# Recount of doubtful rows in a top-32 attention: two branches and an engine loop instead of one branched body

## The chip, the cores and the metric

The kernel runs on one core of one Trainium2 chip. The metric is the time in device microseconds (us) of one execution; before the change the median of three runs is 27915.87 us (27902.57 to 27918.69). The profiled execution is one further run.

## The reference, cut to what matters

The input is 8 images of 64 channels at 56 x 56. A deformable convolution, two layers of sparse self-attention over the 3136 tokens of each image, and a small mixture of experts follow each other. The part at issue is the attention: for each of 8 images and 8 heads, every token keeps only its 32 highest scores.

```python
scores = jnp.einsum('bhqd,bhkd->bhqk', q, kk) * scale
vals, idx = jax.lax.top_k(scores, k)          # k = 32, of 3136 keys
w = jax.nn.softmax(vals, axis=-1)
vg = jnp.take_along_axis(v[:, :, None, :, :], idx[..., None], axis=3)
out = jnp.einsum('bhqk,bhqkd->bhqd', w, vg)
```

It is done twice (two layers), so for 2 x 64 heads.

## The kernel before

`heads` (L668) runs a loop of 8 passes in each layer (L700); one pass is one call of `attend` (L120) for 8 heads. There are thus 16 passes, and each is 200 **tiles**: a head's 3136 query rows are 24 tiles of 128 rows and one of 64.

For each tile TensorE (`scores`, L288) makes the scores of its rows against all keys in four pieces, c = 0 to 3, of two, two, two and one blocks of 448 keys. ScalarE (`keep`, L425) copies each piece from PSUM into one of eight slots of the ring `S`. VectorE (`part_top`, L517) takes the eight largest of each of 28 chunks of 112 keys, k = 0 to 27, one MAX8 instruction a chunk (L521). Between these, after each odd k, it does one of the ten steps of the tile before (`candidates`, L528): the steps find an estimate of the 32nd highest score from the chunks' best (L540 to L553, the last of them signals `found`), and the tenth, at k = 19, marks in `VI` the rows for which the estimate may be wrong (`doubt`, L557). GpSimd (`mask`, L239) and ScalarE (L436) compare the scores with the estimate and leave masks; TensorE adds a large negative number through the masks (L348), ScalarE takes the exponentials (`exps`, L451), TensorE multiplies with the values (L384).

**The check of a group.** Tiles are checked in groups: five groups g of four tiles and a last group of five. TensorE sums the marks of a group with one small matmul (`flag`, L305), which stands in its program ahead of piece `FLAG_AT[g]` of the tile that comes `LATE[g]` tiles (three; two for the last group) after the group's last; it waits for the marks. In VectorE's work on that same tile, `collect` (L567) moves the sums into `FI` ahead of chunk `COLLECT_AT[g]`, together with their maximum in column 31. Ahead of chunk `CHECK_AT[g]` comes `check` (L575): it loads the maximum into a register (L579) and branches (L580). If no row is marked, the branch jumps over the whole body. If one is, then for each tile of the group its own sum is loaded and branched on (L582, L583); for a marked tile `recount` (L590) counts on all 3136 scores how many reach the estimate, and takes the highest count of the rows; this count is loaded (L585) and branched on (L586); where it is over 32, `search` (L602) finds the 32nd score exactly, by three passes of MATCH_REPLACE8 and MAX8 over 3136 scores, and makes the masks anew. The body is written out for each tile of each of the 48 groups of a pass.

The first MAX8 behind the check signals `s_free` (L526). ScalarE's `keep` waits for it before it writes the first piece of the tile that takes the slot of the group's first tile, eight tiles on. A check in tile T frees the slots from the one that tile T + 2 takes, so ScalarE may write nothing of tile T + 2 until VectorE is through with it. TensorE's `fill` waits for `s_free` too.

The order of each engine's work is written out by hand in `works` (TensorE and ScalarE: pieces of scores and units of values, interleaved) and in the loop at L621 (VectorE). Three pairs of PSUM banks stand between TensorE and ScalarE.

The lines that the change touches are the constants at L79 to L81, `check`, `recount`, their calls at L627 to L631 and L641, and two small buffers in `attend_memory`.

Of the kernel before, what the change touches and what calls it, by code (L numbers as in the profile page):

```python
# [4 lines left out]
F32 = mybir.dt.float32  # L5
BF16 = mybir.dt.bfloat16
FP8 = mybir.dt.float8e4
U8 = mybir.dt.uint8
I32 = mybir.dt.int32
ALU = mybir.AluOpType  # L10
ACT = mybir.ActivationFunctionType
AX = mybir.AxisListType

BATCH, CH, HGT, WID = 8, 64, 56, 56
TOK = HGT * WID
# [6 lines left out]
NT = -(-TOK // 128)  # L22
TOKP = NT * 128
TOPK = 32
# [4 lines left out]
def tile_rows(t):  # L29

    return min(128, TOK - 128 * (t % NT))
# [33 lines left out]
RING = 8  # L65
# [10 lines left out]
PENDING = 4  # L76
CHECKS = [range(4 * g, 4 * g + 4) for g in range(5)] + [range(20, NT)]
LATE = [3] * 5 + [2]
FLAG_AT = [2] * 5 + [3]  # L79
COLLECT_AT = [14] * 5 + [18]  # L80
CHECK_AT = [24] * 5 + [26]  # L81
BEHIND = 3
HOLD = 3
PAIRS_ = 3
# [35 lines left out]
def attend(nc, m, base, n):  # L120
# [4 lines left out]
    with semaphores(nc, *names) as sems, nc.Block() as block:  # L125
# [12 lines left out]
        SLOTS = NA if n else NE  # L138
        DELAY = HOLD if n else 0
        first_unit = [next(e for e, (s, _) in enumerate(units) if s == k) for k in range(len(sets))] + [NE]  # L140
        batch = [sum(batch_ends(sets[s][1], p) for s, p in units[:e]) for e in range(NE + 1)]

# [22 lines left out]
        def side(i):  # L165
            return i % 2

        def slot(t):
            return t % RING

        def by_pool(tile):
            return tile < TILES - EDGE

        def mask_at(tile):
            return m.Z[:, tile % MASKS, :]

        def last_mask_at(tile):
            return m.ZA[:, tile % MASKS, :]
# [6 lines left out]
        def masks_made(engine, tile):  # L185
            engine.wait_ge(z_act, tile + 1)
            if by_pool(tile):
                engine.wait_ge(z_pool, tile + 1)
            else:
                engine.wait_ge(z_pool, TILES - EDGE)  # L190
                engine.wait_ge(z_dve, tile + 1 - (TILES - EDGE))
# [90 lines left out]
        def _(pe):  # L282
# [5 lines left out]
            def scores(a):  # L288
                tile, c = divmod(a, AP)
                i, t = divmod(tile, NT)  # L290
                for k in range(len(CHECKS)):
                    before = tile - LATE[k] - CHECKS[k][-1]
                    if c == FLAG_AT[k] and before >= 0 and before % NT == 0:
                        flag(before // NT, k)
# [10 lines left out]
            def flag(i, k):  # L305

                at = slice(CHECKS[k][0], CHECKS[k][-1] + 1)
                pe.wait_ge(viol, NT * i + CHECKS[k][-1] + 1)
                pe.matmul(flags[:, at], m.ones[:, 0:1], m.VI[:, at], start=True, stop=True).then_inc(flag_mm, 1)
# [197 lines left out]
        def _(dve):  # L507
# [9 lines left out]
            def part_top(tile, k, checked=False):  # L517
                rows = tile_rows(tile % NT)
                if k == 0 or piece_of(k) > piece_of(k - 1):
                    dve.wait_ge(a_ev, AP * tile + piece_of(k) + 1)  # L520
                ins = dve.max(m.C[0:rows, tile % 2, TOP_AT + k:RANKED:CHUNKS],  # L521
                              m.S[0:rows, slot(tile), CHUNK * k:CHUNK * k + CHUNK])
                if k == CHUNKS - 1:
                    ins.then_inc(tops, 1)
                if checked:
                    ins.then_inc(s_free, 1)  # L526
# [40 lines left out]
            def collect(i, g):  # L567

                done = len(CHECKS) * i + g + 1
                at = slice(CHECKS[g][0], CHECKS[g][-1] + 1)  # L570
                dve.wait_ge(flag_mm, done)
                dve.tensor_copy(m.FI[32:33, at], flags[:, at]).then_inc(flag_in, 1)
                dve.tensor_reduce(m.FI[32:33, 31:32], flags[:, at], AX.X, ALU.max).then_inc(flag_in, 1)

            def check(i, g):  # L575

                checked = CHECKS[g]
                dve.wait_ge(flag_in, 2 * (len(CHECKS) * i + g + 1))
                flagged = nc.vector.value_load(m.FI[32:33, 31:32], min_val=0, max_val=128)  # L579
                with nc.vector.If(flagged > 0):  # L580
                    for t in checked:
                        n_t = nc.vector.value_load(m.FI[32:33, t:t + 1], min_val=0, max_val=128)  # L582
                        with nc.vector.If(n_t > 0):  # L583
                            recount(i, t)
                            most = nc.vector.value_load(m.NI[0:1, 0:1], min_val=0, max_val=TOK)  # L585
                            with nc.vector.If(most > TOPK):  # L586
                                masks_made(dve, NT * i + t)
                                search(i, t)

            def recount(i, t):  # L590
                rows = tile_rows(t)
                dve.drain()
                dve.tensor_scalar(m.J[0:rows, :], m.S[0:rows, slot(NT * i + t), :], m.M8[0:rows, side(i), t, 31:32], None,
                                  ALU.is_ge, ALU.add, accum_out=m.N[0:rows, 0:1])
                dve.drain()
                for q in range(0, rows, 32):
                    dve.transpose(m.NT[0:32, q:q + 32], m.N[q:q + 32, 0:32])
                dve.drain()
                dve.tensor_reduce(m.NI[0:1, 0:1], m.NT[0:1, 0:rows], AX.X, ALU.max)
                dve.drain()  # L600

            def search(i, t):  # L602
                rows = tile_rows(t)
                S = m.S[0:rows, slot(NT * i + t), :]
                M8 = m.M8[0:rows, side(i), t, :]
                dve.drain()

                for r in range(1, 4):
                    dve.match_replace(S, M8[:, 8 * r - 8:8 * r], S, LOW)
                    dve.drain()  # L610
                    dve.max(M8[:, 8 * r:8 * r + 8], S)
                    dve.drain()
                Z, ZA = mask_at(NT * i + t)[0:rows, :], last_mask_at(NT * i + t)[0:rows, :]
                dve.tensor_scalar(Z, S[:, 0:SPLIT], M8[:, 31:32], None, ALU.is_lt, saturate=False)
                dve.tensor_scalar(ZA, S[:, SPLIT:TOK], M8[:, 31:32], None, ALU.is_lt, saturate=False)
                dve.drain()
                dve.scalar_tensor_tensor(Z, S[:, 0:SPLIT], LOW, Z, ALU.is_gt, ALU.mult, saturate=False)
                dve.scalar_tensor_tensor(ZA, S[:, SPLIT:TOK], LOW, ZA, ALU.is_gt, ALU.mult, saturate=False)
                dve.drain()

            for tile in range(TILES):  # L621
                steps = candidates(tile - 1) if tile else []
                for k in range(CHUNKS):
                    checked = False
                    for g in range(len(CHECKS)):
                        before = tile - LATE[g] - CHECKS[g][-1]
                        if k == COLLECT_AT[g] and before >= 0 and before % NT == 0:  # L627
                            collect(before // NT, g)
                        if k == CHECK_AT[g] and before >= 0 and before % NT == 0:
                            check(before // NT, g)  # L630
                            checked = True  # L631
                    part_top(tile, k, checked)
                    if k % 2 == 1 and steps:
                        steps.pop(0)()
                for remaining in steps:
                    remaining()
            if n:
                for remaining in candidates(TILES - 1):
                    remaining()
                collect(n - 1, len(CHECKS) - 1)  # L640
                check(n - 1, len(CHECKS) - 1)  # L641
                dve.drain().then_inc(s_free, 1)


# [12 lines left out]
def attend_memory(nc, ctx, m):  # L657
    for name, shape, dt in (
            ("Q", [128, 2, TOK], BF16), ("K", [128, 2, TOK], BF16), ("V9", [128, NT * (HD + 1)], F32),
            ("V1", [128, 2, NT, 32], F32), ("S", [128, RING, TOK], F32), ("Z", [128, MASKS, SPLIT], FP8), ("ZA", [128, MASKS, TOK - SPLIT], BF16),  # L660
            ("W", [128, 4, 2, QW], F32), ("O4", [128, QW], F32), ("OS", [HD + 1, 2, QW], F32),
            ("C", [128, 2, RANKED], F32), ("C8", [128, NT], F32), ("M8", [128, 2, NT, 32], F32),
            ("VI", [128, NT], F32), ("J", [128, TOK], U8), ("N", [128, 32], F32), ("NT", [32, 128], F32), ("NI", [1, 1], I32), ("FI", [33, 32], I32), ("P", [128, 2, 3, 4], BF16), ("R", [128, 2, 4], F32),
            ("NEG", [128, 128], BF16), ("identb", [128, 128], BF16)):
        m[name] = ctx.enter_context(nc.sbuf_tensor(name, shape, dt))

# [1659 lines left out]
```

## Time and profile before

| | |
|---|---|
| median of three runs | 27915.87 us |
| the profiled execution | 27903.66 us |
| its span, first to last instruction | 27901.9 us |
| mean granted TensorE clock | 0.955 of full speed |
| instructions | 613843 |

How to read the views. A row of the page's first part gives each engine's busy time, its share of the span and the instruction count. A group's row gives line, engine, operation, what it writes and reads, shapes and count, then busy us and mean ns of one, then the idle time of the engine just before them and what ended it. A row of the waits reads: engine, what it was about to do, who ended the wait, us in total, times, longest us. "issue" means that no semaphore ended the wait: the engine's sequencer had not yet issued the instruction. A row of the timeline gives start and duration in us, then the work, merged where equal instructions follow each other, and in square brackets the idle time before it. A row of the windows gives a stretch, its length, each engine's busy us with instruction counts, the granted clock, the DMA share and GB/s. A row of one source line gives the durations in ns (shortest, median, longest) and the times of the first and last; an engine with a q is its sequencer, which does waits, register work and branches while the engine goes on with what is queued.

### The profile page before, as it was taken

The page shows a single profiled execution, that of the slowest core. Times are in us where ns is not written, and L with a number is a line of the kernel's source. Part 1 is how long each engine was busy: PE and PEld are TensorE (multiplying, and loading weights), DVE is VectorE, ACT ScalarE, POOL GpSimd, SP SyncE. Part 2 cuts the span into 40 slices and gives each one's busy share as a digit, 9 for nine tenths or more (in the row PEclk, how much of TensorE's full clock was granted, in tenths as well). Part 3 has the DMA queues.
Part 4 walks back from the last instruction along what each step waited for, and adds up shares of the span by engine and source line. Part 5 has one row for each costly group of instructions (what it writes and reads, how often), then busy time and mean ns, then how long its engine had stood idle before and what let it go on. Part 6 is the DMA issues. An engine that isn't in the chain of part 4 may idle for free. (4 is left out here: it accounts for less than half of the span.)

```text
span 27901.9 us, 613843 instructions
## 1 busy us (share of the span) xinstructions
PE 24099.2 (86%) x191088; PEld 10911.1 (39%) x191089; DVE 25206.7 (90%) x142022; ACT 23366.7 (84%) x31097; POOL 21435.1 (77%) x8698
## 2 busy tenths in 40 slices
PE   6879898989889898888759889898889898989858
PEld 4634343434334343333334334343334343434322
DVE  7979999999999999999779999999999999999975
ACT  2269999989899899999639899999999999989923
POOL 0059898989889898888519889898889898979800
PEclk8989999999999999999969999999999999999979
DMA  1010000000000000000110000000000000000020
GB/s 54 16 71 7 7 7 6 7 7 6 6 7 7 6 7 7 6 7 7 34 59 7 6 7 6 7 7 7 6 7 7 7 7 6 7 7 6 7 71 36
DMA packets 125925, 385.98 MB, mean 14 GB/s; under 512 B 25012, under 2 KB 83396, under 8 KB 110088
## 3 DMA queue, kind: packets, MB, share of 16 engines
q1 hardware_dynamic: 119016, 323.80, 3.5%
q8 instruction: 1545, 25.31, 0.4%
q14 instruction: 2932, 24.02, 0.3%
q10 hardware_dynamic: 2432, 12.85, 0.1%
HBM read 207.58 MB, written 129.00 MB: 12 GB/s over the span
## 5 line engine op out<-in xcount | busy, mean ns | idle before, releaser
L245 POOL TENSOR_SCALAR Z<-S,M 128x2432 uint8<-128x2432 f32 (+1 forms) x3136 | 20128.0, 6426 | 2038.0 <-PE banks L348 1666.0
L521 DVE MAX8 C<-S 128x8 f32<-128x112 f32 x89600 | 19362.3, 284 | 1134.2 <-issue 557.4
L433 ACT COPY S<-banks 128x896 f32<-128x896 f32 (+1 forms) x12800 | 10291.6, 820 | 689.4 <-issue 479.0
L463 ACT ACTIVATE W<-banks 128x1024 f32<-128x1024 f32 (+1 forms) x9524 | 9777.5, 1027 | 665.2 <-PE banks L348 579.8
L339 PE MATMUL banks<-Q,K 99*128 99x512 bf16 (+2 forms) x22550 | 6210.1, 359 | 1379.3 <-ACT W L463 724.4
L301 PE MATMUL banks<-K,Q 96*128 96x448 bf16 x22400 | 6357.9, 360 | 952.3 <-ACT W L463 417.6
L384 PE MATMUL banks<-W,V 128*32 128x512 f32 (+1 forms) x45100 | 6438.5, 550 | 113.0 <-ACT W L466 78.1
L348 PEld LDWEIGHTS banks<-NEG,Z 128*128 128x128 fp8e4 x61142 | 4118.6, 98 | 1864.6 <-issue 46.3
L348 PE MATMUL banks<-NEG,Z 128*128 128x128 bf16 (+1 forms) x61142 | 4764.4, 218 | 0.0
L339 PEld LDWEIGHTS banks<-Q,K 99*128 99x128 bf16 (+1 forms) x22550 | 1610.1, 98 | 5906.0 <-ACT S L433 2460.3
L442 ACT ACTIVATE ZA<-S,M 128x704 bf16<-128x704 f32 (+1 forms) x3200 | 2880.7, 900 | 177.3 <-DVE M L553 177.3
L301 PEld LDWEIGHTS banks<-K,Q 96*128 96x128 bf16 x22400 | 1571.0, 98 | 3523.7 <-ACT S L433 1973.6
L548 DVE MAX8 M<-C 128x8 f32<-128x92 f32 x9600 | 2469.3, 257 | 1.7
L549 DVE MATCH_REPLACE8 C<-M,C 128x92 f32<-128x92 f32 x9600 | 2458.7, 256 | 0.6 <-issue 0.6
L384 PEld LDWEIGHTS banks<-W,V 128*32 128x32 f32 x45100 | 1107.3, 108 | 1851.5 <-issue 1535.2
L348 PE MATMUL banks<-NEG,ZA 128*128 128x128 bf16 (+2 forms) x19308 | 1655.9, 220 | 0.0
L348 PEld LDWEIGHTS banks<-NEG,ZA 128*128 128x128 bf16 (+1 forms) x19308 | 1371.5, 101 | 465.6 <-issue 31.5
L394 PE MATMUL banks<-O,c_fold 128*9 128x512 f32 (+1 forms) x1804 | 842.4, 549 | 203.5 <-ACT O L474 201.7
L540 DVE MAX8 C<-C 128x8 f32<-128x140 f32 (+1 forms) x3200 | 972.0, 304 | 1.6
L919 POOL MEMSET dc_tap<- 128x5600 f32 x14 | 66.7, 4767 | 1146.6 <-PE banks L942 1002.9
L557 DVE TENSOR_SCALAR VI<-C,M 128x1 f32<-128x1 f32 (+1 forms) x3200 | 870.5, 272 | 0.6
L549 DVE MATCH_VALUE_LOAD C<-M,C 128x8 f32 x9600 | 866.7, 90 | 1.6
(225 smaller groups left out, 14968.2 us busy)
## 6 DMA issues: line engine op xcount, KB each, us to landing
K<-k_parts SPq DMA_DIRECT2D x130, 147.0 KB
Q<-q_parts SPq DMA_DIRECT2D x130, 147.0 KB
q_parts<-pj_parts SPq DMA_DIRECT2D x24, 784.0 KB, 4.8
k_parts<-pj_parts SPq DMA_DIRECT2D x24, 784.0 KB, 8.7
V<-v_rows SPq DMA_DIRECT2D x130, 112.5 KB, 7.5
v_rows<-pj_vt SPq DMA_DIRECT2D x8, 1800.0 KB, 15.1
att<-OS SPq DMA_DIRECT2D x772, 18.0 KB
K<-k_parts SPq DMA_DIRECT2D x130, 98.0 KB
```

The source lines that it names most:

```text
L245: pool.tensor_scalar(mask_at(tile)[0:rows, :].bitcast(U8), m.S[0:rows, slot(tile), 0:SPLIT], m.M8[0:rows, side(i), t, 31:32], None, ALU.is ...
L301: mm = pe.matmul(bank[pair(score_at[a]) + j][0:rows, 0:CW], m.Q[0:ZERO_TO, side(i), 128 * t:128 * t + rows], m.K[0:ZERO_TO, side(i), at:at ...
L339: pe.matmul(bank[b + x // per][0:rows, at:at + w], m.K[0:MAX_AT + 3, side(i), 128 * k:128 * k + rows], m.Q[0:MAX_AT + 3, side(i), QW * g:Q ...
L348: mm = pe.matmul(bank[b + x // per][0:rows, at:at + cols], mask_of(NT * i + t, k, rows), m.NEG[:, 0:cols], start=False, stop=(j == len(set ...
L384: mm = pe.matmul(psO[32 * (k % 4):32 * (k % 4) + 32, 0:w], m.V1[0:rows, side(i), k, :], m.W[0:rows, at, x // per, w * (x % per):w * (x % p ...
L433: act.copy(m.S[0:rows, slot(tile), at:at + CW * w].rearrange("p (a n) -> p a n", a=w), m.AB[0:rows, pair(score_at[a]):pair(score_at[a]) + ...
L442: act.activation(last_mask_at(tile)[0:rows, :], m.S[0:rows, slot(tile), SPLIT:TOK], ACT.Relu, bias=m.M8[0:rows, side(i), t, 31:32], scale= ...
L463: ins = act.activation(m.W[:, e % 4, 0:n_banks, :], m.AB[:, b:b + n_banks, :], ACT.Exp)
L521: ins = dve.max(m.C[0:rows, tile % 2, TOP_AT + k:RANKED:CHUNKS], m.S[0:rows, slot(tile), CHUNK * k:CHUNK * k + CHUNK])
L540: return dve.max(C[:, 0:8], C[:, LOW_AT:RANKED])
L548: steps.append(lambda r=r: chained(lambda: dve.max(top(r), few)))
L549: steps.append(lambda r=r: chained(lambda: dve.match_replace(few, top(r), few, LOW)))
```

## The change

The constants are moved and a fourth is added; the check is split in two.

- `flag` goes from ahead of piece 2 to ahead of piece 1 (last group: 3 to 2), `collect` from chunk 14 to 9 (last group: 18 to 12).
- `count_flagged`, new, at chunk 16 (last group: 19): loads the group's maximum and branches on it. Behind the branch it zeroes `NI`, and a loop of VectorE's sequencer goes over the group's whole tiles: load the tile's sum from a computed address, branch on it, recount from computed addresses, store the highest count in `NI` at a computed place. The half tile of the last group is recounted behind the loop, and the last group's first tile is searched here too.
- `check`, at chunk 26 for all groups, branches on the same register once more, and behind the branch loads the count of each tile, branches on it and searches. The signal `s_free` comes with chunk 26, instead of 24 in the groups of four.
- `search` is as it was.

```diff
-FLAG_AT = [2] * 5 + [3]
-COLLECT_AT = [14] * 5 + [18]
-CHECK_AT = [24] * 5 + [26]
+FLAG_AT = [1] * 5 + [2]
+COLLECT_AT = [9] * 5 + [12]
+COUNT_AT = [16] * 5 + [19]
+CHECK_AT = [26] * 6
...
-            def check(i, g):
+            def count_flagged(i, g):
                 dve.wait_ge(flag_in, 2 * (len(CHECKS) * i + g + 1))
                 flagged = nc.vector.value_load(m.FI[32:33, 31:32], min_val=0, max_val=128)
+                whole = [t for t in CHECKS[g] if tile_rows(t) == 128]
                 with nc.vector.If(flagged > 0):
-                    for t in checked:
-                        n_t = nc.vector.value_load(m.FI[32:33, t:t + 1], min_val=0, max_val=128)
-                        with nc.vector.If(n_t > 0):
-                            recount(i, t)
-                            most = nc.vector.value_load(m.NI[0:1, 0:1], min_val=0, max_val=TOK)
-                            with nc.vector.If(most > TOPK):
-                                masks_made(dve, NT * i + t)
-                                search(i, t)
+                    dve.memset(m.NI[0:1, :], 0)
+                    dve.drain()
+                    with nc.vector.Fori(0, len(whole)) as r:
+                        recount(i, whole[0] + r, (slot(NT * i + whole[0]) + r) % RING, r, 128)
+                    for t in CHECKS[g]:
+                        if tile_rows(t) < 128:
+                            recount(i, t, slot(NT * i + t), t - whole[0], tile_rows(t))
+                    if len(CHECKS[g]) > 4:
+                        search_over(i, CHECKS[g][0], 0)
+                return flagged
+
+            def check(i, g, flagged):
+                with nc.vector.If(flagged > 0):
+                    for k, t in enumerate(CHECKS[g]):
+                        if k or len(CHECKS[g]) <= 4:
+                            search_over(i, t, k)
...
+            def recount(i, column, at, k, rows):
+                n_t = nc.vector.value_load(m.FI[32:33, bass.ds(column, 1)], min_val=0, max_val=128)
+                with nc.vector.If(n_t > 0):
+                    limit = m.M8[0:rows, side(i), :, :].rearrange("p t n -> p (t n)")[:, bass.ds(column * 32 + 31, 1)]
+                    dve.drain()
+                    dve.tensor_scalar(m.J[0:rows, :], scores_at(at, rows, 0, TOK), limit, None,
+                                      ALU.is_ge, ALU.add, accum_out=m.N[0:rows, 0:1])
+                    dve.drain()
+                    for q in range(0, rows, 32):
+                        dve.transpose(m.NT[0:32, q:q + 32], m.N[q:q + 32, 0:32])
+                    dve.drain()
+                    dve.tensor_reduce(m.NT[0:1, 128:129], m.NT[0:1, 0:rows], AX.X, ALU.max)
+                    dve.drain()
+                    dve.tensor_copy(m.NI[0:1, bass.ds(k, 1)], m.NT[0:1, 128:129])
+                    dve.drain()
+
+            def search_over(i, t, k):
+                most = nc.vector.value_load(m.NI[0:1, k:k + 1], min_val=0, max_val=TOK)
+                with nc.vector.If(most > TOPK):
+                    masks_made(dve, NT * i + t)
+                    search(i, t)
```

## Rows read from the trace of the kernel before

**Rows 1.** The page, part 1: busy time of each engine.

```profile
PE 24099.2 (86%) x191088; PEld 10911.1 (39%) x191089; DVE 25206.7 (90%) x142022; ACT 23366.7 (84%) x31097; POOL 21435.1 (77%) x8698
```

**Rows 2.** Windows, two of the 16 passes; busy PE, PEld, DVE, ACT, POOL.

```profile
6149.00:7690.00 1541.00, 1342.99 (x11008) 596.31 (x11008) 1442.05 (x8383) 1387.81 (x1817) 1326.28 (x540) 0.96 0.02 6
...
20534.00:21998.00 1464.00, 1329.35 (x11008) 590.02 (x11008) 1377.55 (x8307) 1385.79 (x1817) 1326.29 (x540) 0.99 0.02 7
```

**Rows 3.** Waits of VectorE, then of ScalarE, in the pass 20534 to 21998.

```profile
DVE C L521 <- ACT S L433: 38.7, 37, 10.6
DVE C L521 <- issue: 31.9, 15, 2.5
DVE FI L572 <- PE banks L309: 4.7, 1, 4.7
...
ACT W L463 <- PE banks L348: 32.7, 60, 0.9
...
ACT S L433 <- issue: 3.3, 1, 3.3
```

**Rows 4.** Waits of ScalarE in the pass 6149 to 7690.

```profile
ACT S L433 <- issue: 73.8, 8, 37.1
```

**Rows 5.** Waits over the whole span.

```profile
DVE C L521 <- issue: 557.4, 259, 4.8
...
ACT S L433 <- issue: 479.0, 78, 37.1
```

**Rows 6.** Timelines of VectorE, then ScalarE, at an unmarked group, near 9230 us.

```profile
9228.12 0.81 DVE L521 MAX8 C<-S 128x8 f32<-128x112 f32 x4
9231.14 1.17 DVE L521 MAX8 C<-S 128x8 f32<-128x112 f32 x6 [2.21 <-issue]
...
9236.43 1.72 ACT L433 COPY S<-banks 128x896 f32<-128x896 f32 x2
```

**Rows 7.** Timeline of VectorE at the next group, near 9258 us.

```profile
9257.63 1.94 DVE L521 MAX8 C<-S 128x8 f32<-128x112 f32 x10
```

**Rows 8.** Timelines of VectorE, then ScalarE, at a marked group, near 5970 us.

```profile
5968.92 0.80 DVE L521 MAX8 C<-S 128x8 f32<-128x112 f32 x4
5970.04 3.48 DVE L593 TENSOR_SCALAR_CACHE_REDUCE J<-S,M 128x3136 uint8<-128x3136 f32 x1 [0.31 <-issue]
...
5974.52 0.27 DVE L599 TENSOR_REDUCE NI<-NT 1x1 int32<-1x128 f32 x1
5978.46 0.64 DVE L521 MAX8 C<-S 128x8 f32<-128x112 f32 x3 [3.67 <-issue]
...
5978.82 1.71 ACT L433 COPY S<-banks 128x896 f32<-128x896 f32 x2 [1.87 <-issue]
```

**Rows 9.** Source lines, sequencer work: checks, recounts, search passes, the pass loop, addresses.

```profile
L582 DVEq TENSOR_LOAD <-FI x298: 297/301/501, 3178.5 to 26130.7; - x149
L582 DVEq FUSED_REGOPS  x298: 183/183/183, 3178.9 to 26131.0; - x149
...
L592 DVEq DRAIN  x76: 17/24/7220, 3181.2 to 26124.1; - x76
...
L610 DVEq DRAIN  x15: 3465/3467/3467, 7101.0 to 24529.9; - x15
...
L700 DVEq ALU_OP  x16: 45/45/52, 3189.7 to 26494.5; - x16
...
L700 DVEq COMPARE_BRANCH  x16: 50/56/63, 3189.8 to 26494.6; - x16
...
L222 SPq FUSED_REGOPS  x896: 37/37/70, 1771.5 to 26487.5; - x180
```

**Rows 10.** DMA queues: packets, MB, share.

```profile
q14 instruction: 2932, 24.02, 0.3%
```

**Rows 11.** Groups of VectorE: a one-element reduction, nearest to the new small operations.

```profile
L573 DVE TENSOR_REDUCE FI<-banks 1x1 int32<-1x4 f32 (+1 forms) x768 | 110.9, 144 | 0.0
```

**Rows 12.** Source line of the flag matmul: who ended TensorE's idle time before it.

```profile
  DVE VI L557: 23.6, 43
```

More of the change, by code:

```diff
@@ L573, in collect @@
                 dve.tensor_reduce(m.FI[32:33, 31:32], flags[:, at], AX.X, ALU.max).then_inc(flag_in, 1)
-            def check(i, g):
-                checked = CHECKS[g]
+            def count_flagged(i, g):
                 dve.wait_ge(flag_in, 2 * (len(CHECKS) * i + g + 1))
                 flagged = nc.vector.value_load(m.FI[32:33, 31:32], min_val=0, max_val=128)
+                whole = [t for t in CHECKS[g] if tile_rows(t) == 128]
                 with nc.vector.If(flagged > 0):
-                    for t in checked:
-                        n_t = nc.vector.value_load(m.FI[32:33, t:t + 1], min_val=0, max_val=128)
-                        with nc.vector.If(n_t > 0):
-                            recount(i, t)
-                            most = nc.vector.value_load(m.NI[0:1, 0:1], min_val=0, max_val=TOK)
-                            with nc.vector.If(most > TOPK):
-                                masks_made(dve, NT * i + t)
-                                search(i, t)
@@ L590, in recount @@
[L590 to L600, printed above, removed]
+                    dve.memset(m.NI[0:1, :], 0)
@@ new lines, in check, with scores_at @@
+            def check(i, g, flagged):
[3 more added lines that the diff above has]
+                            search_over(i, t, k)
+            def scores_at(at, rows, first, n):
+                return m.S[0:rows, :, :].rearrange("p r n -> p (r n)")[:, bass.ds(at * TOK + first, n)]
+            def recount(i, column, at, k, rows):
[13 more added lines that the diff above has]
+                    dve.drain()
@@ L628, in _ @@
                             collect(before // NT, g)
+                        if k == COUNT_AT[g] and before >= 0 and before % NT == 0:
+                            flagged = count_flagged(before // NT, g)
                         if k == CHECK_AT[g] and before >= 0 and before % NT == 0:
-                            check(before // NT, g)
+                            check(before // NT, g, flagged)
                             checked = True
@@ L640, in _ @@
                 collect(n - 1, len(CHECKS) - 1)
-                check(n - 1, len(CHECKS) - 1)
+                flagged = count_flagged(n - 1, len(CHECKS) - 1)
+                check(n - 1, len(CHECKS) - 1, flagged)
                 dve.drain().then_inc(s_free, 1)
@@ L662, in attend_memory @@
             ("C", [128, 2, RANKED], F32), ("C8", [128, NT], F32), ("M8", [128, 2, NT, 32], F32),
-            ("VI", [128, NT], F32), ("J", [128, TOK], U8), ("N", [128, 32], F32), ("NT", [32, 128], F32), ("NI", [1, 1], I32), ("FI", [33, 32], I32), ("P", [128, 2, 3, 4], BF16), ("R", [128, 2, 4], F32),
+            ("VI", [128, NT], F32), ("J", [128, TOK], U8), ("N", [128, 32], F32), ("NT", [32, 160], F32), ("NI", [1, 8], I32), ("FI", [33, 32], I32), ("P", [128, 2, 3, 4], BF16), ("R", [128, 2, 4], F32),
             ("NEG", [128, 128], BF16), ("identb", [128, 128], BF16)):
```

## The prediction

> **What bounds the kernel now.** The page first: four engines are busy for 77 to 90% of the span [rows 1], VectorE most, so no average names the bound. The windows come next, because the change lies in the 16 passes alone. A pass of 1464 us holds 1378 us of VectorE and 1386 of ScalarE; one of 1541 us holds the same ScalarE work [rows 2]. So it is idle time that differs, and the waits tell whose. In the short pass VectorE waits 38.7 us for ScalarE's scores, 37 times, and 31.9 us for "issue" [rows 3]. ScalarE waits 32.7 us for TensorE, but only 3.3 us, once, for "issue" ahead of a copy into the ring. In the long pass that last wait is 73.8 us in 8 cases [rows 4]: 70.5 us more, where the pass is 77 us longer. No copy waits like this unless VectorE has not signalled `s_free`. So the passes run at the pace of TensorE and ScalarE; VectorE follows, with time to spare, and holds them up only at some checks, and then a us of its lateness is a us of the pass. Over the span these holds come to 479 us [rows 5].
>
> Two timelines show which checks. At an unmarked group VectorE stands still for 2.21 us behind the branch, then signals at about 9231.4 us; ScalarE's copy into the slot begins at 9236.4 with no wait [rows 6]: 5.0 us to spare. At the next group, the same check costs nothing [rows 7]. At a marked group the last queued maximum ends at 5969.72 (5968.92 + 0.80), and chunk 24 begins at 5978.46: 8.74 us, of which recount and reduction take 4.75 (5970.04 to 5974.79); ScalarE's copy is held for 1.87 us [rows 8].
>
> **Why some branches stall.** Instructions come in packets of 24.02 MB / 2932 = 8192 bytes [rows 10]; I take 128 instructions a packet, an estimate that the count of stalls must bear out. I count 42 instructions per tile in the body (4 for load and branch, 11 recount, 4 count and branch, 23 search with its waits): a jump of 168 for four tiles, 208 for the last group. If the next packet is already there and the one behind it not, a jump of 168 misses in 41 of 128 places and one of 208 in 81: 40 x 0.32 + 7 x 0.63 = 17 misses a pass. The waits show 15 in the short pass and 259 / 16 = 16 on average, 557.4 / 259 = 2.15 us each [rows 3, 5], so the estimate holds. After the change I count some 30 instructions behind the first branch (about 80 in the last group) and 4 x 27 = 108 behind the second, all below 128, so neither jump passes two borders. **The stalls should go.** The Trainium skill ("Runtime: NRT & Kernel Launch", section "Instruction fetch mechanics") states that a taken branch out of a two-page window waits for a fetch; the rows agree. It gives 16 KiB blocks for most engines; by that no jump of 168 would ever miss, the credit below would be nothing, and the sum 70 us higher. The packets of 8192 bytes decide.
>
> **The change, part by part.**
>
> *Unmarked groups.* About 690 of 768 checks lose a stall of 2.15 us in a third of the places: some 540 us of VectorE's idle time. Worth for the time: nothing, as the 5.0 us to spare was left after such a stall [rows 6], and VectorE then waits longer for ScalarE's scores [rows 3]. The register load at chunk 16 is covered by some 1.2 us of queued maxima, as it is now; the second branch is one compare of 0.056 us [rows 9].
>
> *Marked groups, how many.* 298 tile loads at four or five a group, and 76 recounts, make about 71 groups; 15 / 3 = 5 searches [rows 9].
>
> *Marked groups, before:* 8.74 us [rows 8]. From the end of the reduction to chunk 24 lie four load-and-branch steps: 3.67 / 4 = 0.92 us each.
>
> *Marked groups, after, at chunk 16.* Zeroing and its drain wait until the queue is empty: 0.2 us (a one-element operation takes 0.144 [rows 11]). The loop does four load-and-branch steps at 0.92, each with an ALU_OP and a branch for the loop (0.10 us [rows 9], with the gaps and the jump about 0.25) and an address; addresses take 0.037 us on SP and 0.183 on VectorE [rows 9], I take 0.08: 4 x 1.25 = 5.0. The recount is 4.75, plus two addresses, one copy and two drains: 5.3. Sum 10.5. At chunk 26 four counts are loaded and branched on, 3.7 us, of which 1.2 lie under queued maxima: 2.5. Together 13.0, against 8.74: **4.3 us more per marked group.** From both sides: with addresses free and the loop's steps at 1.0, 3.0; with 0.183 for every address and register step, 6.0. I take 4.3, nearer to the rows of VectorE's own steps. All marked groups hold ScalarE already, so 71 x 4.3 = **+305 us** (213 to 426).
>
> *Credit for stalls.* A marked group in a stalling place, or soon behind one, starts less late: 71 x 0.33 x 2.15 = 50, and about 20 for lateness carried over from the group before: **-70 us** (0 to -110).
>
> *Later signal.* From chunk 24 to 26 are two maxima of 0.18 us (10 take 1.94 [rows 7]): 57 groups of four x 0.35 = **+20 us**; where unmarked, hidden in the 5.0 us.
>
> *The loop across a packet border.* Its 26 or so instructions cross a border in 26 of 128 places: 14 marked groups. The nearest row for a jump to a packet that is not held is 2.21 us; three backward jumps each: 14 x 3 x 2.2 = **+95 us**. It is 0 if the packet just left is still held, and 200 if the way forward then waits too.
>
> *Flag and collect.* A piece is about 2 us (7.3 us a tile, two of seven blocks). TensorE's flag waited for the marks 43 times today, 23.6 us in all [rows 12]; 2 us earlier, the last groups wait oftener, but VectorE is less late without the stalls: +5 us (0 to 40). Scores and values queue behind that wait, and ScalarE behind them. `collect` moves five maxima and two steps, 1.2 us, so it stays behind the earlier flag: 0; VectorE waited for the flag once a pass, at the end, 4.7 us [rows 3]. `found` of the tile before is now behind the recount; ScalarE's masks use it three tiles on: 0. The moved steps issue no DMA and pass no queue of SP or GpSimd.
>
> **Sum:** 27903.7 + 305 - 70 + 20 + 95 + 5 = 28,259 against the profiled execution; the median stands 12 us above that execution: **28,270 us**. The likeliest case's own range, from bounds that will not all fall on one side, is 28,080 to 28,480.
>
> **Rivals.**
>
> *The stalls are paid for.* VectorE is the busiest engine [rows 1] and loses 557 us to fetches. If its lateness slows TensorE or ScalarE elsewhere than at `s_free`, through estimates or masks, up to 540 us come back, less the 305: 27,680. Against it: the 5.0 us to spare, and that the difference between two passes with equal fixed stalls is the holds. Chance 0.10.
>
> *The marked path gets no longer.* If the sequencer's steps at chunk 26 lie wholly under the maxima and loop and addresses cost under 0.1 us a round, 13.0 becomes about 9.5; +0.8 x 71 = 57, less 70, plus 20: 27,920, on either side of no change. For it: the sequencer runs ahead by 1.2 us at each stop. Against it: eight dependent loads cannot hide. Chance 0.12.
>
> *The loop is fetched anew at each round, forward and back.* Place: groups whose loop crosses a border. Price: 2.2 us back and as much forward, three times, 13 us for 14 to 20 groups; it decides from the border's place alone. Adds 95 to 170: about 28,420. The rule named above, a branch out of the window, speaks for it. Chance 0.13.
>
> *The branches still stall:* a body over 128 instructions. The credit goes: 28,340. Chance 0.05.
>
> **How the numbers follow.** The forecast has 0.60. About 0.2% (56 us) is what a measurement can tell from no change. Faster: 0.10 + 0.05 of the second rival; within: 0.05; slower: the rest, 0.80. The range may leave out 0.2: below, the first rival and a part of the second, 0.15; above, 0.05. So 27,900 to 28,530, the upper end from 6.0 us a group.
>
> **What would show it.** Right: VectorE's waits for "issue" ahead of L521 lose about 16 stalls of 2.2 us a pass, its waits for ScalarE's scores grow by as much, and passes with one marked group stay at 1464 us; ScalarE's "issue" waits ahead of L433 grow from 479 to about 800 us; a marked group shows about 10.5 us at chunk 16 and 2.5 at 26. Wrong: short passes fall by some 30 us (the first rival), or a marked group takes under 10 us in all (the second).

## The result, and the profile after

The changed kernel takes 28215.71 us (median of four runs, 28210.22 to 28219.48) against 27911.11 us for the kernel before in the same comparison: 304.6 us more, a ratio of 1.0109 [1.0092, 1.0127]. The profiled execution takes 28219.48 us, 315.8 more than that of before. The forecast was 28,270 us. The total is near, but two terms of the sum were too large, one was far too small and one, the ends of the passes, was missing, so a good part of the nearness is cancellation.

The page, part 1, of the kernel after. Every engine is as busy as in [rows 1]; 73 us more of VectorE and 94 of TensorE are not the 305.

```profile
PE 24193.5 (86%) x191088; PEld 10903.6 (39%) x191089; DVE 25280.0 (90%) x142169; ACT 23373.5 (83%) x31097; POOL 21435.8 (76%) x8698
```

Windows of the two passes of [rows 2], at their new places (busy PE, PEld, DVE, ACT, POOL, granted clock).

```profile
6185.00:7759.00 1574.00, 1348.29 (x11008) 594.86 (x11008) 1448.77 (x8400) 1388.10 (x1817) 1326.34 (x540) 0.96 0.02 6
20777.00:22247.00 1470.00, 1332.40 (x11008) 588.54 (x11008) 1382.46 (x8309) 1386.07 (x1817) 1326.28 (x540) 0.99 0.02 6
```

The long pass, with seven marked groups (the zeroing of `NI` runs seven times in it), grew by 33 us; the short one, with one, by 6. ScalarE's work is the same in both. So the extra time goes with the marked groups, but not all of it. The waits over the whole span, to be laid beside [rows 5]:

```profile
ACT S L434 <- issue: 702.1, 71, 41.1
ACT W L464 <- PE banks L349: 659.9, 1113, 4.6
...
DVE C L522 <- ACT S L434: 637.2, 752, 16.2
...
DVE C L522 <- issue: 556.8, 807, 5.8
```

Two rows say where the time went. ScalarE's waits for `s_free` ahead of a copy into the ring were 479.0 us and are 702.1: 223 more. Its waits for TensorE's units ahead of the exponentials were 579.8 us in 1058 cases and are 659.9: 80 more. VectorE's waits for "issue" ahead of the maxima have kept their sum (557.4 to 556.8), but 259 waits became 807: another kind of wait. VectorE's waits for ScalarE's scores, 545.8 us before, are 637.2, and ScalarE's waits for TensorE's scores went from 142.1 us to 158.0. In the short pass, beside [rows 3] (the last row is ScalarE's wait in the long pass, beside [rows 4]):

```profile
DVE C L522 <- ACT S L434: 48.2, 59, 8.5
...
ACT W L464 <- PE banks L349: 35.8, 60, 1.9
...
ACT S L434 <- issue: 7.0, 1, 7.0
```

```profile
ACT S L434 <- issue: 97.5, 7, 41.1
```

The short pass has 3.7 us more of the one wait and 3.1 of the other. Next, the marked group of [rows 8] again, VectorE and behind the dots ScalarE (start, duration, work, idle time before it).

```profile
6002.96 0.23 DVE L550 MATCH_REPLACE8 C<-M,C 128x92 f32<-128x92 f32 x1
6003.41 0.07 DVE L582 MEMSET NI<- 1x8 int32 x1 [0.22 <-issue]
6004.84 3.48 DVE L608 TENSOR_SCALAR_CACHE_REDUCE J<-S,M 128x3136 uint8 x1 [1.37 <-issue]
...
6009.75 0.14 DVE L616 CAST NI<-NT 1x1 f32 x1 [0.15 <-issue]
6013.71 0.46 DVE L522 MAX8 C<-S 128x8 f32<-128x112 f32 x2 [3.82 <-issue]
...
6017.80 0.81 DVE L522 MAX8 C<-S 128x8 f32<-128x112 f32 x4 [1.89 <-issue]
...
6018.16 1.71 ACT L434 COPY S<-banks 128x896 f32<-128x896 f32 x2 [5.17 <-issue]
```

The first stop lasts from 6003.19 (the end of the last step ahead of the branch) to 6013.71: 10.52 us. Three rounds of the loop pass behind the recount in 3.82 us, 1.27 a round with what ends the loop. The second stop is 1.89 us. ScalarE's copy is now held for 5.17 us instead of 1.87. At the unmarked group of [rows 6], the stall of 2.21 us is gone, a gap of 0.33 stands at chunk 16, and nothing at chunk 26, as the ten maxima from chunk 20 on run through it. The seventh of them, chunk 26, ends at about 9316.6 (9315.30 + 7 x 0.186); ScalarE's copy into the freed slot begins 6.4 us later, with no wait:

```profile
9314.25 0.46 DVE L522 MAX8 C<-S 128x8 f32<-128x112 f32 x2 [0.33 <-issue]
...
9315.30 1.86 DVE L522 MAX8 C<-S 128x8 f32<-128x112 f32 x10
...
9322.97 1.72 ACT L434 COPY S<-banks 128x896 f32<-128x896 f32 x2
```

To put one number on all marked groups, I took from the timelines the starts of the maxima on both sides of each branch, less what the same two starts lie apart without a branch: the **marked path**. Over the 69 marked groups that lie inside a pass it was 11.33 us on average and is 15.62: 4.3 more (groups with one recount: 8.94 and 12.92, medians). Ahead of a marked group VectorE now starts its tile 2.12 us behind ScalarE, where it was 3.06. Over the 683 unmarked checks inside a pass, 247 lost over 1.2 us before (543 us together); now none does, at either stop.

### The profile page after: what moved, and what is told of

Read it like the earlier page. It is cut to its first block and busy times, and to the rows that moved or that the text cites. A ratio compares the mean times of both kernels' runs of the same rounds, so it can differ in the third digit from the quotient of the medians.

```text
span 28217.7 us, 616941 instructions
## 1 busy us (share of the span) xinstructions
PE 24193.5 (86%) x191088; PEld 10903.6 (39%) x191089; DVE 25280.0 (90%) x142169; ACT 23373.5 (83%) x31097; POOL 21435.8 (76%) x8698
## 5 line engine op out<-in xcount | busy, mean ns | idle before, releaser
L522 DVE MAX8 C<-S 128x8 f32<-128x112 f32 x89600 | 18943.9, 267 | 1236.5 <-ACT S L434 637.2
L434 ACT COPY S<-banks 128x896 f32<-128x896 f32 (+1 forms) x12800 | 10286.8, 819 | 929.4 <-issue 702.1
L464 ACT ACTIVATE W<-banks 128x1024 f32<-128x1024 f32 (+1 forms) x9524 | 9773.9, 1027 | 746.1 <-PE banks L349 659.9
L549 DVE MAX8 M<-C 128x8 f32<-128x92 f32 x9600 | 2282.6, 238 | 1.7
L550 DVE MATCH_REPLACE8 C<-M,C 128x92 f32<-128x92 f32 x9600 | 2282.1, 238 | 0.0
L1006 ACT ACTIVATE dc_d<-banks,c_omb 128x224 f32<-128x224 f32 x378 | 158.2, 447 | 735.7 <-PE banks L955 734.2
```

The lines of the kernel that those rows point to most:

```text
L434: act.copy(m.S[0:rows, slot(tile), at:at + CW * w].rearrange("p (a n) -> p a n", a=w), m.AB[0:rows, pair(score_at[a]):pair(score_at[a]) + ...
L464: ins = act.activation(m.W[:, e % 4, 0:n_banks, :], m.AB[:, b:b + n_banks, :], ACT.Exp)
L549: steps.append(lambda r=r: chained(lambda: dve.max(top(r), few)))
L550: steps.append(lambda r=r: chained(lambda: dve.match_replace(few, top(r), few, LOW)))
```

## The experiments

Each is timed against the kernel before, run beside it: 27905.0 us beside `flag_back`, `unrolled`, `stalls_back` and `halves`, 27909.72 beside `stalls_flag_back`, 27903.16 beside the others. "More than before" is against that; two experiments are compared by these differences.

**Is the 80 us of TensorE the earlier flag?** `flag_back` puts flag and collect of the changed kernel where they were.

```diff
-FLAG_AT = [1] * 5 + [2]
-COLLECT_AT = [9] * 5 + [12]
+FLAG_AT = [2] * 5 + [3]
+COLLECT_AT = [14] * 5 + [18]
```

> The changed kernel with the flag matmul and the collect step back in their old places (piece 2 and chunk 14; last group piece 3 and chunk 18); the split check stays. Theory A (the marked groups' longer path, passed on one to one, is most of the loss; the earlier flag is a small extra that makes TensorE wait for the marks): about 65 us below the changed kernel, 28,150. Theory B (the moved flag is the main loss): below 28,000. If the flag cost nothing: 28,215.

It takes 28129.68 us, 1.008 [1.0066, 1.0094]: 225 more than before, 80 less than the changed kernel; my reading expected 65 less. ScalarE's wait for the units is back where it was:

```profile
ACT S L434 <- issue: 717.0, 71, 41.8
...
ACT W L464 <- PE banks L349: 580.6, 1080, 4.6
```

The other direction, `flag_alone`, moves nothing but the flag of the kernel before.

```diff
-FLAG_AT = [2] * 5 + [3]
+FLAG_AT = [1] * 5 + [2]
```

> The kernel before with the flag matmul alone moved to piece 1 (last group 2). Theory A: TensorE waits for the marks and a piece of scores is pushed back by 0.2 us once a head: 50 to 85 us above the kernel before, 27,960 to 27,995. If the flag costs only where the marked path is long: no change.

It takes 27993.04 us, 1.0031 [1.0019, 1.0044]: 90 more. ScalarE's row is that of the changed kernel:

```profile
ACT W L463 <- PE banks L348: 660.6, 1082, 6.7
```

Its waits for scores grow by 45 us as well (142.1 to 187.6), and its holds fall by as much (479.0 to 433.8).

So the flag's place costs 80 to 90 us, with the old check and with the new one. The source line of the flag's matmul shows how: TensorE's wait for the marks, 23.6 us in all before [rows 12], is 99.1 us after, 6.9 in `flag_back` and 157.8 in `flag_alone`. Units for ScalarE queue behind it on TensorE.

**What do the loop and its computed addresses cost?** `unrolled` writes the recounts of the four tiles out again, in the changed kernel.

```diff
-                    with nc.vector.Fori(0, len(whole)) as r:
-                        recount(i, whole[0] + r, (slot(NT * i + whole[0]) + r) % RING, r, 128)
                     for t in CHECKS[g]:
-                        if tile_rows(t) < 128:
-                            recount(i, t, slot(NT * i + t), t - whole[0], tile_rows(t))
+                        recount(i, t, slot(NT * i + t), t - whole[0], tile_rows(t))
```

> The changed kernel with the engine loop written out: the four recounts stand one behind the other with fixed addresses, behind the same first branch. Theory A: a marked group gets about 1.5 us shorter (loop steps and computed addresses), 71 groups: about 110 us below the changed kernel, 28,105. If the loop were free, or its cost hidden: 28,215. If the loop were the whole loss (4.35 us a group): 27,900.

28128.76 us, 1.0081 [1.0068, 1.0095]: 81 less than the changed kernel. The marked path falls from 15.62 to 13.73 us, 130 us over 69 groups, and ScalarE's holds fall by 110:

```profile
ACT S L434 <- issue: 591.7, 71, 40.0
```

The time fell by less, and by less than the 110 us expected: the check at the end of a pass, with the longer body to jump over, takes 4.5 us again where the changed kernel needs 2.3 (from the end of `collect` to the pass loop's branch); over the passes whose last group is unmarked that is 31 us. Of the 4.3 us that the change adds to a marked group, 1.9 are the loop with its computed addresses. The other 2.4 hold the second set of loads and branches (2.1 us of idle time at the second stop, in the median), the zeroing and the copy, which were not tried apart.

**Does the loop pay for a packet border?** The trace after answers this without a run. In nine marked groups of four the rounds of the loop take longer; they lie at five places of the program, and at these five places it is so each time. This fits a packet border inside the loop, though the trace does not show the border itself. This one recounts the third tile, so two rounds lie ahead:

```profile
12802.61 0.07 DVE L582 MEMSET NI<- 1x8 int32 x1 [0.21 <-issue]
12807.06 3.48 DVE L608 TENSOR_SCALAR_CACHE_REDUCE J<-S,M 128x3136 uint8 x1 [4.38 <-issue]
```

4.38 less the 1.37 us of the group above, where the first tile is the marked one, is 3.01 us for two rounds: 1.5 a round. The other groups of four that recount the third tile take mostly 3.7 to 3.8 us to it, so 1.2 a round. The whole first stop, with one recount, takes 11.3 to 11.5 us in the nine groups and 10.4 to 10.9 in the others. A round across the border thus costs about 0.3 us more, a group 0.9 us and the nine groups 8 us, far from the 2.2 us for each jump that the sum took.

**Are the stalls at unmarked groups worth nothing?** `stalls_back` adds behind the second branch a body of 64 instructions under a condition that never holds, so the jump is long again and the work done is the same.

```diff
                 with nc.vector.If(flagged > 0):
+                    with nc.vector.If(flagged > 127):
+                        for _ in range(64):
+                            dve.memset(m.NI[0:1, :], 0)
                     for k, t in enumerate(CHECKS[g]):
```

> The changed kernel with 64 small writes put behind a branch that is never true, inside the second check body, so that the second branch of an unmarked group jumps over some 175 instructions again. Theory A (a stall at an unmarked group is hidden by ScalarE's spare time, and only adds lateness to later marked groups and to the end of each pass): 65 to 110 us above the changed kernel, about 28,300, with about 16 stalls of 2.2 us a pass back. Theory C (the stalls are paid for in full): about 540 us above it, 28,750.

28389.09 us, 1.0172 [1.0158, 1.0186]: 179 more than the changed kernel. That is over the 65 to 110 that my reading expected, and a third of what the rival did.

```profile
DVE C L522 <- issue: 1036.6, 1224, 5.5
ACT S L434 <- issue: 774.2, 73, 42.3
```

251 of the 683 unmarked checks stall again, at the second stop and 1.3 us each in the median, where 2.2 was expected. VectorE's "issue" waits grow by 480 us; the holds grow by 72. Some of that is not stalls: the added branch stands in the marked path as well, which is 16.03 us instead of 15.62, 28 us over 69 groups. To see whether the rest came by way of the early flag, whose marks are late when VectorE is late (TensorE's wait for them rises from 99.1 to 227.8 us here), `stalls_flag_back` adds the same body to `flag_back`.

> The changed kernel with both edits at once: the 64 small writes that are never reached (stalls back) and the flag and collect in their old places. Theory F (the stalls at unmarked groups cost little by themselves; most of the 173 us that they cost in the changed kernel comes through the earlier flag, whose wait for the marks rose from 99 to 228 us): 70 to 110 us above the changed kernel with the flag back (28,130), so 28,200 to 28,240. Theory G (the stalls cost 173 us whatever the flag does): 28,300.

28293.11 us, 1.0136 [1.012, 1.0153]: 383 more than before and 159 more than `flag_back`. The wait for the marks is only 36.9 us now, but the holds grew by 110:

```profile
DVE C L522 <- issue: 1016.2, 1270, 5.5
ACT S L434 <- issue: 827.2, 84, 43.3
```

So the theory that most of it comes through the early flag missed. Lateness finds a way into the time whichever the place of the flag: 20 us of the 179 go with it, and 159 stay. Of these, 26 are again the added branch in the marked path (15.95 instead of 15.57). The holds account for 110 in all, and the check at the end of each pass, where VectorE has no other work, for some 33; that one was read from the trace and not tried alone.

**Is it the length of one jump?** `halves` keeps the check of the kernel before and cuts its body into parts of two tiles, each behind a branch of its own on the same register, one straight after the other. By the count of the prediction, 42 a tile, no jump is then longer than 84 instructions.

```diff
-                with nc.vector.If(flagged > 0):
-                    for t in checked:
+                for part in (checked[0:2], checked[2:4], checked[4:]):
+                    if len(part) == 0:
+                        continue
+                    with nc.vector.If(flagged > 0):
+                        for t in part:
...
```

> The kernel before, with its one check body of four (five) tiles cut into bodies of two tiles, each behind a branch on the same register, all still at chunk 24 (26), nothing else moved. No jump is longer than 86 instructions. Theory A: a marked group's path stays within 0.2 us of 8.9, its lateness falls by 0.9 us, each pass end by 2: about 90 us below the kernel before, 27,820. Theory C: over 450 us below, under 27,450. If neither lateness nor the pass end counts: no change.

This missed: 27971.05 us, 1.0022 [1.0013, 1.0031], 66 more than before, of which 35 are longer holds and the rest was not traced. The stalls did not go. Of the 683 unmarked checks 269 lose over 1.2 us (247 before), 2.36 us in the median (2.23 before). The waits, and the timeline of one such check:

```profile
DVE C L521 <- issue: 711.6, 590, 4.7
ACT S L433 <- issue: 513.6, 83, 37.4
...
DVE C L521 <- ACT S L433: 465.9, 332, 12.0
```

```profile
2494.54 0.81 DVE L521 MAX8 C<-S 128x8 f32<-128x112 f32 x4
2497.74 1.16 DVE L521 MAX8 C<-S 128x8 f32<-128x112 f32 x6 [2.39 <-issue]
```

So the length of a single jump is not the whole condition: two jumps in succession that together pass as many instructions stall like one. A new theory, which the next experiment tests: what counts is the time between the crossing of one packet border and the next. The Trainium skill ("Runtime: NRT & Kernel Launch", section "Instruction fetch mechanics") says that a sequencer fetches the next page while it executes the current one, in sequence; by that the packet behind the next is asked for only when a border is crossed, and a second crossing right behind the first finds it under way. The 2.36 us of this run agree with that.

**Put time between the two jumps.** `apart` has the check of the kernel before, written out, with flag and collect at their old places; it takes the group's first two tiles at chunk 16 (last group: 20) and the others at chunk 26, with the search in each part. Between the two jumps lie ten maxima and two steps, about 2.2 us; in the last group six maxima, 1.2 us.

```diff
+FIRST_AT = [16] * 5 + [20]
+CHECK_AT = [26] * 6
...
+            def first_part(i, g):
...
+                check(i, CHECKS[g][0:2], flagged)
...
+                            check(before // NT, CHECKS[g][2:], flagged)
```

> The kernel before, its check body cut in two (two tiles, and the rest) behind two branches on one register, as in the cut at chunk 24 that was tried, but the first part at chunk 16 (last group 20) and the second at chunk 26, ten maxima later; flag and collect stay. Theory D (two short jumps stall like a long one if they follow at once, as the packet behind the next is only asked for when a border is crossed; they do not if some 2 us of work lie between): stalls at unmarked groups mostly gone, lateness at marked groups about 1 us less, signal two maxima later: 27,850 to 27,900. Theory E (the cut itself costs, wherever it lies): 27,970, as with both parts at chunk 24.

27847.02 us, 0.998 [0.9971, 0.9989]: 56 less than before, and the quickest version so far. Its waits, and the marked group of [rows 8], VectorE and then ScalarE:

```profile
DVE C L522 <- ACT S L434: 579.2, 699, 11.8
...
DVE C L522 <- issue: 502.9, 924, 2.9
ACT S L434 <- issue: 424.4, 66, 37.0
```

```profile
5967.69 3.48 DVE L598 TENSOR_SCALAR_CACHE_REDUCE J<-S,M 128x3136 uint8<-128x3136 f32 x1 [0.84 <-issue]
...
5974.51 0.46 DVE L522 MAX8 C<-S 128x8 f32<-128x112 f32 x2 [2.06 <-issue]
...
5977.22 0.81 DVE L522 MAX8 C<-S 128x8 f32<-128x112 f32 x4 [0.50 <-issue]
...
5977.58 1.71 ACT L434 COPY S<-banks 128x896 f32<-128x896 f32 x2 [1.19 <-issue]
```

No stall of over 1.2 us is left at the first stop, and none at the second of the groups of four; there at most some 0.6 us is lost. The 67 that are left at the second stop, 1.3 us each, are all in the last group, with its six maxima between the jumps. The marked path is 11.0 us (11.33 before), the hold of this group 1.19 us where it was 1.87, and all holds 424.4 where they were 479.0: 55 us less, about the gain. 69 x 0.33 = 23 of it are the shorter marked path; the rest is put down to VectorE coming less late.

`apart_early` is the same with all places a few chunks earlier, so that `s_free` comes with chunk 22. The edit is shown against `apart`.

```diff
-COLLECT_AT = [14] * 5 + [18]
-FIRST_AT = [16] * 5 + [20]
-CHECK_AT = [26] * 6
+COLLECT_AT = [11] * 5 + [16]
+FIRST_AT = [13] * 5 + [18]
+CHECK_AT = [22] * 5 + [26]
```

> The same cut, but collect at chunk 11 (last group 16), first part at 13 (18) and second at 22 (26), so that the ring slots are signalled free two maxima earlier than in the kernel before and four earlier than in the cut at 16 and 26. Theory D: as there, and 57 marked groups hold ScalarE some 0.35 to 0.7 us less: 27,800 to 27,860, the quickest of all. If the later signal of the changed kernel costs nothing: equal to the cut at 16 and 26.

27848.66 us, 0.998 [0.9971, 0.9989]: no different. The holds fell by another 18 us (406.5), but the time did not: ScalarE's waits for TensorE's scores rose from 142.8 to 165.1 us.

It gives a third distance, too. In its last group the second jump is the same as in `apart`, over three tiles, but eight maxima and a step, 1.7 us, lie between the jumps. An unmarked last group in `apart`, then the same one here:

```profile
2098.44 1.16 DVE L522 MAX8 C<-S 128x8 f32<-128x112 f32 x6 [0.52 <-issue]
2100.83 0.81 DVE L522 MAX8 C<-S 128x8 f32<-128x112 f32 x4 [1.23 <-issue]
```

```profile
2097.11 1.15 DVE L522 MAX8 C<-S 128x8 f32<-128x112 f32 x6
2099.11 0.81 DVE L522 MAX8 C<-S 128x8 f32<-128x112 f32 x4 [0.85 <-issue]
```

At 69 of the 100 unmarked last groups VectorE loses time there in both kernels, 1.3 to 1.6 us in `apart` and 0.7 to 1.1 here; at the other 31 in neither. The 69 lie at the same places of the program. So the loss shrinks as the time between the jumps grows: 2.36 us in the median with none, 1.3 with 1.2 us, 0.8 with 1.7 us, at most about 0.6 with 2.2 us (there the second jump is over two tiles). That is what the theory says.

**The later signal.** `signal24` moves the second stop of the changed kernel back to chunk 24.

```diff
-CHECK_AT = [26] * 6
+CHECK_AT = [24] * 5 + [26]
```

> The changed kernel with the second check, and with it the signal that frees the ring slots, at chunk 24 again for groups of four. Theory A (later signal passed on at marked groups): about 20 us below the changed kernel, 28,195. Theory D adds that only eight maxima now lie between the two jumps, so that up to 0.3 us of stall comes back where both cross a border: between 28,190 and 28,230.

28235.07 us, 1.012 [1.0104, 1.0135]: 27 more than the changed kernel by the differences to the kernel before, though the two intervals overlap. The gain that the sum had for it is not there. VectorE's waits for "issue" are up to 592.1 us and the marked path to 15.88: with two maxima fewer ahead of the second stop, less of its loads lies beside work, as I read it.

## Why the prediction was near, and where it was wrong

Between the two profiled executions lie 315.8 us. The views divide them so: holds of ScalarE at `s_free` +223; its waits for TensorE's units behind the early flag +80; its waits for TensorE's scores +16 (with the flag back they are 135.6 us, so they go with the flag); the check at the end of each pass is 2.1 us shorter (from the end of `collect` to the pass loop's branch 4.4 us before, 2.3 after), about -29 over the 14 passes whose last group is unmarked, and 5.2 us longer in the two where it is marked (12.0 and 17.1), +10; 315.8 - 223 - 80 - 16 + 29 - 10 = some 16 us are left that I can't give to a row.

- **What bounds the kernel** held: the loss sits in the holds at marked groups. That VectorE "holds them up only at some checks" was too strong: the end of a pass, below, is another place.
- **Marked path.** +4.3 us was forecast and 4.3 measured, with 10.5 us at chunk 16 (10.4 to 10.9 measured in groups of four whose loop is not slowed) and 2.5 at chunk 26 (mostly 1.9 to 2.2). The groups are 71, as the zeroing of `NI` ran 71 times.
- **Credit for stalls.** -70 us was forecast. VectorE starts a marked group's tile 0.94 us less late, and 69 x 0.94 = 65. Path and credit together make 69 x (4.3 - 0.94) = 232, and the holds grew by 223, to 702 and not to the 800 that was named as a sign.
- **The loop across a packet border** failed: +95 us was forecast for 14 groups and 8 measured in nine, which the 4.3 already contain. The step that failed is the price of a jump back: I took the 2.21 us of a jump to a packet that is not held. A round across a border costs 0.3 us more, which fits a packet that is still held when the loop jumps back to it; that it is held is inferred. The lower bound, 0, was nearly the case.
- **The later signal** failed too: +20 us was forecast, and undoing it gains nothing. What it costs in waiting it seems to give back in cover, which was not tried apart.
- **Flag and collect** was the term mis-sized most: +5 us with 40 as its upper bound, and 80 to 90 measured. "The last groups wait oftener, but VectorE is less late" took the 43 waits of [rows 12] as nearly all there would be. They were the cases that the old place left over; a piece earlier 92 cases wait, for 157.8 us, with the old check, and 76 for 99.1 with the new one. The less late VectorE saves 59 of those 158 us and only some 10 of the 90 in the time.
- **Unmarked groups.** The count held: 16 stalls a pass are gone, none is left. So did the claim that a stall costs nothing at its own group, outside the pass ends. In the trace before, 17 of the 47 places in a pass stall each time their group is unmarked and the other 30 never do; 17 was the forecast's count too, and so the place in the program decides. By the rows, what the stalls were worth by carrying on is the credit above and the pass ends, 65 + 29 = 94 us; added back, they cost 130 to 150 without the added branch, neither nothing nor the rival's 540. The claim that the load and the second branch are covered was off: the stop at chunk 16 leaves a gap of some 0.33 us, and with the second stop of the marked groups that is why VectorE's "issue" waits kept their sum. Two signs named for being right thus missed: these waits did not shrink, and the waits for ScalarE's scores grew by 91 us and not by the stalls' 540.
- **The end of a pass** was not in the sum. There VectorE's check has no other work beside it, so the stall was on the path of 14 passes, 2.1 us each; in the other two the longer marked path was, 5.2 us each.
- **TensorE's clock** was not in the sum either. Around one long hold of the kernel after (windows, then ScalarE's timeline):

```profile
7026.00:7031.00 5.00, 4.49 (x42) 1.94 (x42) 4.56 (x7) 4.85 (x8) 5.00 (x1) 1.00 0.10 29
...
7036.00:7041.00 5.00, 0.00 (x0) 0.00 (x0) 3.67 (x20) 0.00 (x0) 2.27 (x1) 0.50 0.07 27
7041.00:7046.00 5.00, 2.53 (x12) 1.28 (x12) 3.85 (x24) 3.24 (x4) 4.15 (x1) 0.50 0.01 2
7046.00:7051.00 5.00, 5.00 (x36) 2.47 (x36) 5.00 (x31) 4.14 (x7) 0.00 (x0) 0.69 0.00 0
7051.00:7056.00 5.00, 4.65 (x32) 1.71 (x30) 5.00 (x32) 4.88 (x6) 3.15 (x1) 1.00 0.00 0
```

```profile
7042.51 0.91 ACT L434 COPY S<-banks 128x896 f32<-128x896 f32 x1 [11.62 <-issue]
...
7045.39 1.02 ACT L464 ACTIVATE W<-banks 128x1024 f32<-128x1024 f32 x1 [0.25 <-PE banks L349]
7046.65 0.58 ACT L449 CAST Q<-banks 3x512 bf16<-3x512 f32 x1 [0.24 <-PE banks L320]
...
7048.48 1.02 ACT L464 ACTIVATE W<-banks 128x1024 f32<-128x1024 f32 x1 [0.31 <-PE banks L349]
```

TensorE stands still while ScalarE is held for 11.62 us; its granted clock falls from 1.00 to 0.50 (from 2.4 to 1.2 GHz) and is still there when work returns at 7042.5. ScalarE, freed, then waits for TensorE three times more, 0.80 us together. In the kernel before, the clock falls to 0.50 at the same hold too, there 8.29 us long. The mean clock of the run fell from 0.955 to 0.949, but in `flag_back`, with the long holds and a mean of 0.951, ScalarE waits no longer for TensorE than before (580.6 us for units and 135.6 for scores, against 579.8 and 142.1). So the clock makes little of the difference.

- **The range.** Its upper end, 28,530, does not come from 6.0 us a group alone, which gives 28,390; it takes the upper bounds of the loop and of the flag as well.

Of the rivals, "the stalls are paid for" was true for about a sixth of its 540 us (94) by the rows, and a quarter by the two runs that put stalls back. "The marked path gets no longer" and "fetched anew at each round" did not happen, and the branches no longer stall.

## What to carry to other kernels

A rare path that already holds up another engine pays in full for every load, branch and loop round added to it, and here 71 groups of 768 outweighed the 247 stalls taken out of the others. Before a small operation is moved earlier, ask what its producer does then: the count of waits at its old place tells only which cases that place left over. To take stalls out of jumps, shorten the jumps and leave work between them, as in the version 56 us faster than before; shortening alone cost 66 us.

## What the runs showed of the hardware

- Two short jumps in direct succession stall VectorE like one long jump (2.36 against 2.23 us). With work between them the first never loses over 1.2 us, and what the second loses shrinks with the time between: 1.3 us after 1.2 us of work, 0.8 after 1.7, at most about 0.6 after 2.2.
- A jump stalls by its place in the program: 17 of 47 places of a pass stall each time their group is unmarked, 30 never.
- At five places of the program a round of the engine loop takes 1.5 us and not 1.2, which fits a packet border inside the loop; a forward jump that stalls takes 2.2 us.
- 540 us of stalls taken out of the busiest engine were worth 94 us here by the rows, and 130 to 150 when put back; the same engine's 4.3 us more at 69 places, 297 us, came through nearly in full: the holds grew by 223, with the 65 of the credit 288.
